# A float32 product on TensorE replaced by three passes over a rounded part and its rest

### What is the reference?

```python
kv_in = jnp.concatenate([x, l], axis=1)
kv = kv_in @ Wkv
k, v = jnp.split(kv, 2, axis=-1)
...
w = jnp.einsum('bhqd,bhkd->bhqk', q * scale, k * scale)
w = jax.nn.softmax(w.astype(jnp.float32), axis=-1).astype(q.dtype)
out = jnp.einsum('bhqk,bhkd->bhqd', w, v)
...
return out @ Wo
```

### Which lines change?

The product with the key rows was one float32 matmul. It becomes three matmuls on `float32r` tiles, which hold a rounded float32: high part by high part, low by high, high by low. ScalarE writes the high parts, of the transposed probabilities (`round_pT`, new) and of the key rows; VectorE writes the exact rests from PSUM minus the high part (`keep_pT`, and `rows_low`, new). On VectorE `keep_pT` moves to a later place in units 0, 1, 2 and 3.

```diff
+            def round_pT(t, k):                                # ScalarE
+                m, ss = t * 4 + (k - 1), (k - 1) % 2
+                act.wait_ge(pT_ps, m + 1)
+                act.wait_ge(t_ps, count(m - 1))
+                nc.scalar.activation(pT_hi[:, ss], ps_pT[:], ACT.Copy).then_inc(pT_hi_done, 1)
...
                         nc.scalar.activation(u_sb[:, 1 - c // 2, :, h:h + 2, :].rearrange("p n h s -> p h n s"),
                                              ps_u[:].rearrange("p (h n s) -> p h n s", h=2, s=S), ACT.Copy).then_inc(u_done, 1)
+                    if unit_on(t, k - 1):
+                        round_pT(t, k)
...
-                        nc.scalar.activation(kv_rows[:, (t + 2) % KV_RING], KV_BACK.rearrange("p (b d) -> p b d", b=BT),
-                                             ACT.Copy).then_inc(kv_done, 1)
+                        nc.scalar.activation(kv_hi[:, (t + 2) % KV_RING], KV_BACK.rearrange("p (b d) -> p b d", b=BT),
+                                             ACT.Copy).then_inc(kv_hi_done, 1)
...
                 def keep_pT(k):                                # VectorE
                     m, ss = t * 4 + (k - 1), (k - 1) % 2
-                    dve.wait_ge(pT_ps, m + 1)
-                    dve.wait_ge(t_ps, count(m - 1))
-                    nc.vector.tensor_copy(pT[:, ss], ps_pT[:]).then_inc(pT_done, 1)
+                    dve.wait_ge(pT_hi_done, m + 1)
+                    nc.vector.tensor_tensor(pT_lo[:, ss], ps_pT[:], pT_hi[:, ss].bitcast(F32), ALU.subtract).then_inc(pT_lo_done, 1)
...
+                def rows_low():
+                    dve.wait_ge(kv_hi_done, t + 3)
+                    nc.vector.tensor_tensor(kv_lo[:, (t + 2) % KV_RING], KV_BACK.rearrange("p (b d) -> p b d", b=BT),
+                                            kv_hi[:, (t + 2) % KV_RING].bitcast(F32), ALU.subtract).then_inc(kv_lo_done, 1)
...
                 if on(t, 0):
                     inverse_sum(0)
-                if unit_on(t, -1):
-                    keep_pT(0)
...
                 if on(up, 2):
                     z1_mean()
+                if unit_on(t, -1):
+                    keep_pT(0)
...
                 if on(t, 0):
                     inverse_sum(1)
+                if on(up, 2):
+                    x1_norm()
                 if unit_on(t, 0):
                     keep_pT(1)
-                if on(up, 2):
-                    x1_norm()
+                if on(t, 2):
+                    rows_low()
...
                 if on(t, 0):
                     inverse_sum(2)
+                if on(t, -4):
+                    place_all()
                 if unit_on(t, 1):
                     keep_pT(2)
-                if on(t, -4):
-                    place_all()
...
                 if on(t, 0):
                     inverse_sum(3)
-                if unit_on(t, 2):
-                    keep_pT(3)
                 if on(up, 3):
                     pick_keys()
                     kv_product()
+                if unit_on(t, 2):
+                    keep_pT(3)
...
             def turn_probs(t, k):                              # TensorE
                 m, ss = t * 4 + (k - 1), (k - 1) % 2
                 pe.wait_ge(p_done, m + 1)
-                pe.wait_ge(pT_done, m)
+                pe.wait_ge(pT_lo_done, m)
...
-                pe.wait_ge(pT_done, m + 1)
-                pe.wait_ge(kv_done, m // 4 + 1)
+                own = m // 4 % KV_RING
+                pe.wait_ge(pT_hi_done, m + 1)
+                pe.wait_ge(kv_lo_done, m // 4 + 1)
                 pe.wait_ge(t_done, m)
-                nc.tensor.matmul(ps_t[:], kv_rows[:, m // 4 % KV_RING, b], pT[:, ss], start=True, stop=True).then_inc(t_ps, 1)
+                nc.tensor.matmul(ps_t[:], kv_hi[:, own, b], pT_hi[:, ss], start=True, stop=False)
+                nc.tensor.matmul(ps_t[:], kv_lo[:, own, b], pT_hi[:, ss], start=False, stop=False)
+                pe.wait_ge(pT_lo_done, m + 1)
+                nc.tensor.matmul(ps_t[:], kv_hi[:, own, b], pT_lo[:, ss], start=False, stop=True).then_inc(t_ps, 1)
```

More of the change, by code:

```diff
@@ L129, in decoder_layer @@
         KV_RING = 4
-        kv_rows = sb("kv_rows", [P, KV_RING, BT, D])
+        kv_hi = sb("kv_hi", [P, KV_RING, BT, D], F32R)
+        kv_lo = sb("kv_lo", [P, KV_RING, BT, D], F32R)
         kvT = sb("kvT", [P, 4, 4, S])
@@ L149, in decoder_layer @@
         probs_n = sb("probs_n", [P, 2, UP, P])
-        pT = sb("pT", [P, 2, UP * P])
+        pT_hi = sb("pT_hi", [P, 2, UP * P], F32R)
+        pT_lo = sb("pT_lo", [P, 2, UP * P], F32R)
         x2T = sb("x2T", [P, 2, P])
@@ L269, in decoder_layer @@
         neg_top_done g_lat_set kv_ps z1_done z1_stats z1_moments z1_eps z1_rstd x1_done l_hat_done
-        kv_done kvT_ps kvT_done lT_done upper_done score_split u_ps u_done s_ps max_done exp_done inv_done p_done pT_ps pT_done
+        kv_hi_done kv_lo_done kvT_ps kvT_done lT_done upper_done score_split u_ps u_done s_ps max_done exp_done inv_done p_done pT_ps pT_hi_done pT_lo_done
         t_ps t_done o_ps z2_done z2_stats z2_moments z2_eps z2_rstd x2_done
@@ L278, in decoder_layer @@
          neg_top_done, g_lat_set, kv_ps, z1_done, z1_stats, z1_moments, z1_eps, z1_rstd, x1_done, l_hat_done,
-         kv_done, kvT_ps, kvT_done, lT_done, upper_done, score_split, u_ps, u_done, s_ps, max_done, exp_done, inv_done,
-         p_done, pT_ps, pT_done, t_ps, t_done, o_ps, z2_done, z2_stats, z2_moments, z2_eps, z2_rstd,
+         kv_hi_done, kv_lo_done, kvT_ps, kvT_done, lT_done, upper_done, score_split, u_ps, u_done, s_ps, max_done, exp_done, inv_done,
+         p_done, pT_ps, pT_hi_done, pT_lo_done, t_ps, t_done, o_ps, z2_done, z2_stats, z2_moments, z2_eps, z2_rstd,
          x2_done, x2T_ps, x2T_done, gate_ps, logits_done, gexp_done,
@@ L1286, in period @@
                         pe.wait_ge(logits_done, min(t - 2, NT))
-                        pe.wait_ge(kv_done, min(t + 3, NT))
+                        pe.wait_ge(kv_lo_done, min(t + 3, NT))
                         nc.tensor.matmul(B_RANK, ones[:], seen[:, p], start=True, stop=False)
```

### What does the profiler show before the change?

One profiled execution on the slowest core, in us unless ns is written; L12 is line 12 of the kernel. 1 busy time (PEld: TensorE's weight loads), 2 busy tenths in 40 slices (PEclk: granted clock), 3 DMA queues, 4 the chain that ended last, 5 costly groups with the idle time before them and its releaser, 6 DMA issues.

```text
span 1582.7 us, 36487 instructions
## 1 busy us (share of the span) xinstructions
PE 1422.7 (90%) x10509; PEld 1234.4 (78%) x10509; DVE 1109.3 (70%) x4107; ACT 1031.3 (65%) x3827; POOL 913.6 (58%) x1231
## 2 busy tenths in 40 slices
PE   5699999999999999999999999999999299999940
PEld 4588888888788888788888788888787299999940
DVE  4366777767777777777767777766766478888858
ACT  2377777777777777776777776777766156565535
POOL 3355556566556566566666566666544245555568
PEclk8599999999999999999999999999999699999975
DMA  2000000000000000000000000000000567888846
GB/s 80 11 11 8 15 15 16 19 15 17 15 17 15 19 15 16 15 17 15 18 15 17 15 17 16 17 15 17 11 10 10 150 205 241 244 247 243 237 136 204
DMA packets 88576, 96.24 MB, mean 61 GB/s; under 512 B 11177, under 2 KB 74796, under 8 KB 88258
## 3 DMA queue, kind: packets, MB, share of 16 engines
q1 hardware_dynamic: 68690, 71.96, 15.7%
q0 software_dynamic: 8896, 16.94, 3.1%
q10 hardware_dynamic: 10800, 5.06, 1.2%
HBM read 71.62 MB, written 23.35 MB: 60 GB/s over the span
## 4 chain that ended last, share of the span: by engine, by line
PE 70%; DVE 13%; ACT 8%; DMA 4%; issue 2%; POOL 1%; SPq 1%; ACTq 0%; POOLq 0%; DVEq 0%
PE ps_s L1198 15%; PE ps_o L1211 11%; PE ps_t L1231 10%; ACT probs L602 7%; PE ps_pT L1221 5%; PE ps_t L1361 4%; PE ps_u L1361 3%; PE ps_u L1246 3%; DMA f_x<-x_rows 3%; PE ps_a L1297 3%; DVE neg_max L753 3%; PE ps_u L1248 3%; PE ps_u L1247 3%; DVE pT L765 3%; DVE k_pick L808 2%
## 5 line engine op out<-in xcount | busy, mean ns | idle before, releaser
L602 ACT ACTIVATE probs<-ps_s,neg_max 128x128 f32<-128x128 f32 x1024 | 362.6, 366 | 289.5 <-DVE neg_max L753 289.5
L492 POOL TENSOR_TENSOR probs_n<-probs,inv_sum 128x512 f32<-128x512 f32 x256 | 265.9, 1039 | 252.3 <-DVE inv_sum L759 250.3
L1198 PE MATMUL ps_s<-kvT,u_sb 128*128 128x128 f32 x2048 | 281.2, 280 | 0.0
L1198 PEld LDWEIGHTS ps_s<-kvT,u_sb 128*128 128x128 f32 x2048 | 255.2, 192 | 33.3 <-issue 31.8
L1231 PE MATMUL ps_t<-pT,kv_rows 128*128 128x512 f32 x512 | 262.2, 594 | 0.8 <-DVE pT L765 0.8
L1211 PE MATMUL ps_o<-value_w,tT 128*128 128x128 f32 x2048 | 260.5, 275 | 2.6 <-ACT tT L613 2.4
L753 DVE TENSOR_REDUCE neg_max<-ps_s 128x4 f32<-128x512 f32 x256 | 176.2, 688 | 103.4 <-PE ps_s L1198 103.0
L1211 PEld LDWEIGHTS ps_o<-value_w,tT 128*128 128x128 f32 x2048 | 244.0, 192 | 4.5 <-ACT tT L613 4.5
L549 POOL DMA_INDIRECT y_rows<-wvT,f_id x144 | 143.9, 999 | 134.1 <-DVE wvT L1112 108.9
L602 ACT ACTIVATION_READ_ACCUMULATOR probs<-ps_s,neg_max 128x1 f32 x1024 | 207.7, 203 | 0.0
L504 POOL DMA_INDIRECT x_rows<-routed,pos_i x128 | 136.5, 1067 | 120.4 <-DVE pos_i L944 102.1
(11 more groups left out here) (235 smaller groups left out, 3177.8 us busy)
## 6 DMA issues: line engine op xcount, KB each, us to landing
u_sb<-in_expert_w SPq DMA_DIRECT2D x45, 578.0 KB, 4.4
tT<-in_expert_w SPq DMA_DIRECT2D x27, 578.0 KB
f_x<-x_rows SPq DMA_DIRECT2D x72, 130.0 KB, 2.4
tT<-y_rows SPq DMA_DIRECT2D x32, 256.0 KB, 3.4
x_raw<-in_x SPq DMA_DIRECT2D x64, 64.0 KB, 1.8
c_raw<-in_ctx_in SPq DMA_DIRECT2D x64, 64.0 KB, 2.0
out<-u_sb ACTq DMA_DIRECT2D x16, 256.0 KB, 2.7
y_rows<-wvT,f_id POOLq DMA_INDIRECT x144
```

The costliest lines, as they stand in the source:

```text
L492: nc.gpsimd.tensor_tensor(probs_n[:, sl], probs[:, sl], inv_sum[:, sl, :].rearrange("p (u o) -> p u o", o=1).to_broadcast([P, UP, P]), ALU ...
L602: last = nc.scalar.activation(probs[:, sl, j], ps_s[sl][:, j * P:(j + 1) * P], ACT.Exp, bias=neg_max[:, sl, j:j + 1], accum_out=sums[:, sl ...
L1198: last = nc.tensor.matmul(ps_s[sl][:, j * P:(j + 1) * P], u_sb[:, c // 2, BT * p + b, h:h + 2].rearrange("p h s -> p (h s)"), kvT[:, c, 2 ...
```

### What were the times without the change?

| what | value |
|---|---|
| time, median of three | 1581.06 us |
| the profiled execution's own time, and its span | 1584.51 us, 1582.7 us |
| busy share of the span: TensorE, VectorE, ScalarE, GpSimd | 90%, 70%, 65%, 58% |
| busy between 100 and 1150 us: TensorE, VectorE, ScalarE, GpSimd | 1019.49, 743.59, 760.63, 637.89 us |
| granted TensorE clock between 100 and 1150 us | 1.00 |
| L1231, product with key rows, float32, 512 matmul instructions of 512 columns | 262.2 us |
| L765, VectorE copy `pT` of 512 columns, 256 times | 676 ns each |
| L753, VectorE row maxima of 512 columns, 256 times | 688 ns each |
| L638, ScalarE copy of 512 columns, 256 times | 607 ns each |
| one period, from the first `row_max` of a tile to that of the next (801.18 to 819.40 us) | 18.22 us |

### What happened to the run time?

Run time went up by 6.7%.

The change takes 1686.98 us (median of eight runs, 1681.21 to 1691.94) against 1581.88 us before, measured beside it: a ratio of 1.0668 (95% interval 1.0646 to 1.069), 105 us more.

The account below looks back on a forecast made before the run. TensorE was taken to bound most of a period before, and a joined ScalarE and VectorE chain after. With 1.4 and 0.3 us lost, a period grows by about 1.65 us, 64 by 105 us: 1686 us, range 1640 to 1718.

Parts of the forecast that it names:

- The second unit pays most: Second unit: key-row copy ends 0.48 us later, `rows_low` waits for it, the third row maxima start 1.4 us late.
- The third unit pays 0.3 us: Third unit: its new chain from maxima to rest takes near 4.75 us in place of 4.41, 0.3 us lost.
- TensorE's saving buys nothing: Product with the key rows: three passes save 0.14 us each, 36 us over 256 units, but TensorE then has slack.
- The gain without the waits: Whole kernel: if the queues absorb the new waits, TensorE's whole saving shows, 1545 us; faster by over 0.5% had chance 0.06.
- The first was to stay as it was: First unit: stays bound by VectorE's own work, no loss given.
- the fourth was to change little: Fourth unit: changes little, since its chain over ScalarE comes to about 5.3 us already.

### Why was the prediction right?

It forecast 1686 us, and 1686.98 were measured. The cause is the one it named: ScalarE and VectorE now wait for each other around the rounding, each in a fixed order of its own. In one period VectorE's rest of the probabilities waited for ScalarE's rounding in three of four units (0.56, 1.64 and 0.49 us), the rest of the key rows waited once (0.69 us), and the row maxima stood behind them. The number that shows it: the kernel before with three rounded passes and no rests took 1552.34 us; with ScalarE's and VectorE's added work as spare instructions that nobody waits for, 1592.72 us, 1.0069 of before; the change has instructions of much the same lengths and takes 1.0668. The 6.0 points between them (a point is 0.01 of the time before), 94 us, come with the waits that join those instructions and with the places of the rests. The added work by itself costs the other 2.3 points over the passes alone, some 37 us, for which the forecast had no term of its own.

The mechanism was right, but that the total came within 1 us is luck. The forecast's own terms, 1.4 us lost in the second unit and 0.3 in the third, add to 1.7 us a period (1.76 from the unrounded figures), 109 to 113 us over 64 periods; it took 1.65 us and 105 us without saying why.

Microseconds from one row maximum to the next, read off the timelines (a unit is one sequence and eight heads, four units make a period, and there are 64 periods):

```
unit   before   three passes alone   and added work, nobody waits   the change
0      4.93     4.93                 4.93                           5.15
1      3.57     3.56                 3.92                           4.96
2      4.41     3.97                 4.13                           4.73
3      5.31     5.31                 5.39                           5.14
sum    18.22    17.77                18.37                          19.98
```

- **The second unit pays most (forecast 1.4 us, measured 1.39).** ScalarE's new copy of the probabilities delays its copy of the key rows; VectorE's rest of the key rows waits for that, and the next row maxima wait behind the rest: VectorE stood idle for 0.56 us before the one rest and 0.69 us before the other. With only the rest of the key rows moved behind the maxima, this unit fell from 4.96 to 3.84 us, and the kernel took 1643.44 us.
- **The third unit pays 0.3 us (measured 0.32).** Its chain of maxima, exponentials, `qkv` copies, `u_sb`, rounding and rest, summed to 4.75 us mostly from lengths in the trace of before, took 4.73 us. VectorE had waited 1.31 us for scores there before, and that wait is gone: most of the longer chain fell into it.
- **TensorE's saving buys nothing (right in the change).** With one float32 product in place of the three passes, the change took 1687.40 us. Forecast as 0.14 us each, the saving was 0.16 us (0.70 against 0.86).
- **The gain without the waits was put too high.** If no wait had cost anything, 1545 us were forecast, the saving of all 256 products (36 us). The three passes alone gave 1552.34 us, 25 us under the kernel before: only the third unit got shorter, so TensorE bounded less of the period than was assumed.
- **Two units were off, and cancelled in part.** The first was to stay as it was and grew by 0.22 us, the fourth was to change little and lost 0.17 us. The period grew by 1.76 us where 1.65 were forecast; 64 times that would be 113 us, but several of the first and last periods, in which some stages are off, grew less, and 105 us were measured.

Neither the order nor the two waits can be priced one at a time. With the rest of the key rows in its place, but the probabilities copied by VectorE without waiting for ScalarE, the kernel took 1566.19 us: that rest alone costs 0.8 points over the passes alone (about 13 us), and its place costs 2.5 points (about 40 us) beside the other wait. And with the rest of the key rows and three of the four rests of the probabilities moved behind the row maxima the kernel still took 1667.28 us, because the transposes of the next unit need the one PSUM bank that the rest is read from: TensorE then waited 1.20 us for it, and the row maxima 2 us for scores.

The Trainium skill, "PSUM — Partial Sum Buffer", section "Engine vs sequencer instructions", says that the queues of ScalarE, VectorE and GpSimd are strictly first in, first out. The trace agrees: row maxima whose scores were long there started only when the rest in front of them was through (0.2 us of waiting of their own in the whole run, 103.4 us before). In one period of the change TensorE's products for the maxima of the third unit ended at 816.13 us; the maxima started at 817.61 us, behind the rest of the key rows, which ran from 817.27 to 817.69 (neighbours on an engine overlap a little).

The rounding also holds the PSUM bank longer, and TensorE's transposes waited 97.5 us for it in the change. The trace doesn't show that this costs time there: ScalarE's rounding never waited for the transposes (0.0 us), the row maxima waited 0.2 us in all, and the chain of waits through one period (802.3 to 822.4 us) has no step on TensorE. Between 400 and 1100 us ScalarE waited for row maxima alone (179.2 us), and VectorE, but for under 1 us, for ScalarE alone: 118.5 us for exponentials, 94.4 for the rounding, 24.3 for the key rows. How the 94 us divide between the handovers and the moved places stays open: no run had the rounding's wait with the rests of the probabilities in the old place.

### What carries over to other kernels?

Before a copy is split into a part on one engine and a rest on another, write down for each new wait what stands behind it in the waiting engine's list, and follow that back to the engine it waits for: here this sum, from lengths in the trace of before, came within 0.1 us in each of the two units that carried the loss. A wait that the next step takes up when it is alone can cost far more once another wait makes it longer and uses that slack (0.8 points against 2.5 here). A buffer that two engines read one after the other also comes free later, so moving the second reader back can move the wait to the engine that refills it: here 1.0 of 6.7 points came back.

### What did the runs show of the hardware?

That the first unit grew by 0.22 us was not expected: VectorE's copy of the probabilities out of PSUM (`keep_pT`), now the rest, only moved behind other work of VectorE there, and the rest didn't wait. The timeline of the kernel before, and then that of the kernel after, shows what changed:

```profile
803.54 0.68 DVE L765 COPY pT<-ps_pT 128x512 f32<-128x512 f32 x1
...
803.85 1.03 POOL L492 TENSOR_TENSOR probs_n<-probs,inv_sum 128x512 f32<-128x512 f32 x1
804.13 0.78 DVE L919 TENSOR_SCALAR routed<-gexp,den_i 128x2 f32<-128x2 f32 x1
...
805.11 0.15 DVE L925 COPY routed<-rids 128x2 int32<-128x2 int32 x1
```

```profile
810.17 1.03 POOL L494 TENSOR_TENSOR probs_n<-probs,inv_sum 128x512 f32<-128x512 f32 x1
810.18 1.04 DVE L940 COPY routed<-rids 128x2 int32<-128x2 int32 x1
```

A copy of two integers per partition took 1.04 us and ended with GpSimd's normalization of the probabilities, 811.22 against 811.20; before, where the normalization was over when it started, it took 0.15 us. Before, another small operation (L919) was held instead, 0.78 us to 804.91, as GpSimd ended at 804.88; after, it took 0.22 us. So the longer hold replaces a shorter one, 0.33 us more of the two together. The copy out of PSUM kept its 0.68 us while GpSimd worked, and so had used part of the time in which the small operations are held. Moved behind them, it left them to meet the normalization. With the probabilities copied in the old place again (the kernel of 1566.19 us) the first unit took 4.93 us, as before. In other units the same moves went the other way: a small operation of the fourth unit (`k_pick`) fell from a median of 0.63 us to 0.20, and a norm of the second (`rows`) from 0.70 to 0.32. No run moved the places alone, so what the holds cost in all is not shown.

The Trainium skill, "SBUF — State Buffer", section "SBUF: two separate sides", describes a port pair that VectorE and GpSimd share as an exclusive lock, held for a whole instruction, and the trace agrees: the small copy was held to the end of GpSimd's instruction, and the copy out of PSUM was not.
